# Interaction sums of a recommendation tower: another order of the products, 31 slabs of sums instead of 32

### What does this kernel compute?

```python
def _cin_layer(x_prev, x0, W, b):
    return jnp.einsum('bik,bjk,hij->bhk', x_prev, x0, W) + b[None, :, None]
# inputs: e [2048, 26, 32]; W1 [128, 26, 26]; W2 [128, 128, 26]
x1 = _cin_layer(inputs, inputs, W1, b1)
x2 = _cin_layer(x1, inputs, W2, b2)
res = jnp.concatenate([x1, x2], axis=1)
z = jnp.sum(res, axis=-1)                      # [2048, 256]
h = jnp.concatenate([z, dense_ctx], axis=1)    # [2048, 272]
h = jnp.maximum(h @ W_top1 + b_top1, 0.0)      # 512
h = jnp.maximum(h @ W_top2 + b_top2, 0.0)      # 256
y = h @ W_top3                                 # 1
```

### What was edited?

The 64 sums of pairs X-Y for each of 10 fields C need 640 rows of slabs. Before, six fields filled three slabs and four lay in spare quarters of eight slabs of `rows1`. Now the columns of `rows1` are ordered so that six more slabs have a spare quarter each; three fields fill one slab and half of another, and seven lie in spare quarters (14 slabs in all). The slab count goes from 32 to 31. The half of the slab that has no sums has weights of zero and is read with the rest. `copy_rows0` has six copies for an octet instead of four, the pairs are formed by 15 products for a tile instead of 12 (those of X and Y by nine instead of six), and the terms of the weights are copied by as many more instructions. Two quads of slabs lose their place ahead of the terms (`V_AHEAD`) and take their own terms slab by slab.

```diff
-SQUARES = ((X, 0, ((F - X, 1, 1),)), (C, 0, ((X, 1, 1),)))
-NEIGHBOURS = ((X, 1, (((F - X) // 2, 2, 2),)), (C, 1, ((X // 2, 2, 2),)))
-THIRDS = ((X, 2, ((4, 4, 4), (2, 1, 0))), (C, 2, ((2, 4, 4), (2, 1, 0))))
-FOURTHS = ((X, 3, ((4, 4, 4), (2, 1, 0))), (C, 3, ((2, 4, 4), (2, 1, 0))))
-OCTS = tuple((lo, 4, ((4, 1, 0), (4, 0, 1))) for lo in (X, Y, C))
-LAST2 = ((C, 8, ((8, 1, 0), (2, 0, 1))),)
+RUNS = ((LO1 + 1, X, X, ((2, 3, 8, 8), (3, 1, 1, 1))),
+        (LO1 + 7, X, X + 1, ((2, 1, 8, 8),)),
+        (LO1 + 9, C, C, ((10, 1, 1, 1),)),
+        (LO1 + 19, C, C + 1, ((5, 1, 2, 2),)),
+        (LO1 + 24, C, C + 2, ((2, 2, 4, 4), (2, 1, 1, 0))),
+        (LO1 + 28, C, C + 3, ((2, 2, 4, 4), (2, 1, 1, 0))),
+        (BLOCK_X, X, X + 2, ((4, HALF, 4, 4), (2, 1, 1, 0))),
+        (BLOCK_X + 2, X, X + 3, ((4, HALF, 4, 4), (2, 1, 1, 0))),
+        (BLOCK_X + 4, X, X + 4, ((4, 8, 1, 0), (4, 1, 0, 1))),
+        (BLOCK_X + 36, Y, Y + 4, ((4, 8, 1, 0), (4, 1, 0, 1))),
+        (BLOCK_X + 8, X + 4, X + 4, ((2, 32, 8, 8), (4, 1, 1, 1))),
+        (BLOCK_X + 24, X + 3, X + 3, ((2, 32, 8, 8),)),
+        (BLOCK_X + 25, X + 2, X + 3, ((2, 32, 8, 8), (3, 1, 2, 2))),
+        (BLOCK_C, C, C + 4, ((4, 4, 1, 0), (4, 1, 0, 1))),
+        (BLOCK_C + 16, C, C + 8, ((8, 2, 1, 0), (2, 1, 0, 1))))
...
-XH = 3
-SPLIT, SPARE = XYR // 2, 3 * P // 4
+QUAD = 32
+SPLIT = XYR // 2
+SPARE_AT = ((1, X, 0, 3, 3), (2, Y, 1, 3, 3), (3, C, 0, 6, 4), (3, C + 4, 1, 6, 4))
+XYC_AT = ((0, 0, 0, 2), (0, XYR, 2, 1))
...
-S_G = S_XYC + XH
+S_G = S_XYC + 2
...
+    w[XYR:P, S_XYC + 1] = 0.0
...
-        SLABS = [*range(S_1 + 1 + X, NS), *range(S_1 + 1, S_1 + 1 + X), *range(S_XYC, S_G), S_1, S_XY, S_G]
+        SLABS = [S_1 + 1 + j for lo, hi in ((X + 3, Y), (Y + 3, F), (X, X + 3), (Y, Y + 3), (C, X)) for j in range(lo, hi)]
+        FIRST_SPARE = S_1 + 1 + X
+        SLABS += [*range(S_XYC, S_G), S_1, S_XY, S_G]
...
-        V_AHEAD = range(6)
+        V_AHEAD = (0, 1, 4, 5)
...
         def term_xys(copy, role, xyc, js):
-            for h in range(2):
-                term_xy(copy, role, xyc, h * XH, (h + 1) * XH, X, Y, h * XYR)
-            for h in range(2):
-                ins = term_xy(copy, role, js[:, h * SPARED:(h + 1) * SPARED], 2 * XH, X, X + 4 * h, X + 4 * h + 4, SPARE)
+            for k, at, c, n in XYC_AT:
+                term_xy(copy, role, xyc[:, k:k + n], c, n, X, Y, at)
+            for q, j, h, c, n in SPARE_AT:
+                ins = term_xy(copy, role, js[:, j:j + n], c, n, X + 4 * h, X + 4 * h + 4, q * QUAD)
             return ins
...
-                    if not ahead and s > S_1:
-                        pe.matmul(to, SP[:, S_1, :], w2_sb[:, s - S_1 - 1, :], start=True, stop=False)
...
+                    if not ahead and X <= j < X + 3:
+                        pe.matmul(to, own[:, 0, :], w2_sb[:, j, :], start=True, stop=False)
+                        pe.matmul(to, own[:, 3, :], w2_sb[:, 3 + j - X, :], start=False, stop=False)
...
                 for n, s in enumerate(SLABS):
-                    if s == S_1 + 1:
+                    if s == FIRST_SPARE:
                         for r in range(2):
                             pe.wait_ge(s_e0[r], OCT // 2 * (t + 1) + FREE)
...
-            term_runs(act_copy, 0, SP_J, RUNS_XY)
+            term_runs(act_copy, 0, SP_J, RUNS_XY).then_inc(s_runs[0], 1)
+            act.wait_ge(s_runs[0], 1)
             term_xys(act_copy, 0, SP_XYC, SP_J).then_inc(s_terms[0], 1)
...
                 sums = rows0(o)[0:XYR]
-                act.activation(To[0:XYR, u, o, S_XY:S_G], sums[:, 0:1 + XH], ACT.Copy)
-                act.activation(To[XYR:P, u, o, S_XYC:S_G], sums[:, 1 + XH:1 + 2 * XH], ACT.Copy)
+                act.activation(To[0:XYR, u, o, S_XY:S_G], sums[:, 0:S_G], ACT.Copy)
+                act.activation(To[XYR:P, u, o, S_XYC:S_XYC + 1], sums[:, S_G:S_G + 1], ACT.Copy)
                 for k in range(2):
                     act.wait_ge(s_e1[k], OCT * t + o + 1 + FREE)
-                for h in range(2):
-                    spared = S_1 + 1 + h * SPARED
-                    ins = act.activation(To[SPARE:P, u, o, spared:spared + SPARED],
-                                         sums[h * SPLIT:(h + 1) * SPLIT, 1 + 2 * XH:N0], ACT.Copy)
+                for q, j, h, c, n in SPARE_AT:
+                    ins = act.activation(To[q * QUAD:(q + 1) * QUAD, u, o, S_1 + 1 + j:S_1 + 1 + j + n],
+                                         sums[h * SPLIT:(h + 1) * SPLIT, 1 + c:1 + c + n], ACT.Copy)
                 ins.then_inc(s_e0[o % 2], 1)
```

More of the change, by code:

```diff
@@ L67 @@
 C_ONE = XYR + F
[L70 to L77, removed]
-SQUARES = ((X, 0, ((F - X, 1, 1),)), (C, 0, ((X, 1, 1),)))
-NEIGHBOURS = ((X, 1, (((F - X) // 2, 2, 2),)), (C, 1, ((X // 2, 2, 2),)))
-THIRDS = ((X, 2, ((4, 4, 4), (2, 1, 0))), (C, 2, ((2, 4, 4), (2, 1, 0))))
-FOURTHS = ((X, 3, ((4, 4, 4), (2, 1, 0))), (C, 3, ((2, 4, 4), (2, 1, 0))))
-OCTS = tuple((lo, 4, ((4, 1, 0), (4, 0, 1))) for lo in (X, Y, C))
-LAST2 = ((C, 8, ((8, 1, 0), (2, 0, 1))),)
+LO1 = C_ONE
+BLOCK_X, BLOCK_C, HALF = LO1 + 32, LO1 + 96, 16
+RUNS = ((LO1 + 1, X, X, ((2, 3, 8, 8), (3, 1, 1, 1))),
[13 more added lines that the diff above has]
+        (BLOCK_C + 16, C, C + 8, ((8, 2, 1, 0), (2, 1, 0, 1))))
+NQ = LO1 + 128
 assert (C, X, Y, F) == (0, 10, 18, 26)
-RUNS, NQ = pair_runs(C_ONE + 1, (SQUARES, NEIGHBOURS, THIRDS, FOURTHS, OCTS, LAST2))
 def run_pairs(c, l, m, dims):
[L91 to L96, removed]
+    for i in itertools.product(*(range(d[0]) for d in dims)):
+        yield tuple(at + sum(a * d[k] for a, d in zip(i, dims)) for k, at in ((1, c), (2, l), (3, m)))
+assert sorted(c for run in RUNS for c, _, _ in run_pairs(*run)) == list(range(LO1 + 1, NQ))
+HI1 = NQ
 R0, R1 = XYR + NF, HI1 - LO1
@@ L107, in field_columns @@
     return slice(field_column(lo), field_column(lo) + hi - lo)
-XH = 3
-SPLIT, SPARE = XYR // 2, 3 * P // 4
-SPARED = X - 2 * XH
-assert 2 * SPARED == 8
+QUAD = 32
+SPLIT = XYR // 2
+SPARE_AT = ((1, X, 0, 3, 3), (2, Y, 1, 3, 3), (3, C, 0, 6, 4), (3, C + 4, 1, 6, 4))
+XYC_AT = ((0, 0, 0, 2), (0, XYR, 2, 1))
+C_SPARE = 8
 NG = (P - XYR) // NF
@@ L189, in weight_scale @@
     w[0, S_1 + 1:S_1 + N1] = 1.0
+    spares = {(q, j) for q, j0, _, _, n in SPARE_AT for j in range(j0, j0 + n)}
     row = {(l, m): c - LO1 for run in RUNS for c, l, m in run_pairs(*run)}
@@ L193, in weight_scale @@
         for j in range(F):
-            others = {tuple(sorted((l, j))), tuple(sorted((m, j)))} - {(l, m)}
-            if all(row.get(p, P) > r for p in others):
+            taken = lambda p, k: ((row[p] // QUAD, k) in spares, row[p])
+            others = [(p, k) for p, k in ((tuple(sorted((l, j))), m), (tuple(sorted((m, j))), l))
+                      if p in row and p != (l, m)]
+            if all(taken(p, k) > taken((l, m), j) for p, k in others):
                 w[r, S_1 + 1 + j] = 1.0 / {1: 6, 2: 2, 3: 1}[len({l, m, j})]
-    spare = w[SPARE:P, S_1 + 1:S_1 + 1 + 2 * SPARED]
-    assert not spare.any()
-    spare[:] = 1.0
+    for q, j in spares:
+        spare = w[q * QUAD:(q + 1) * QUAD, S_1 + 1 + j]
+        assert not spare.any()
+        spare[:] = 1.0
+    w[XYR:P, S_XYC + 1] = 0.0
     return w
@@ L252, in dlrm_program @@
         SM = one_hot_f32[:, 0:F * P].rearrange("p (j x) -> p j x", x=P)
-        SM_XY = T[:, F:F + XH, 0:P]
-        own = sb("own_weights", [P, 5, P])
+        SM_XY = T[:, F:F + S_G - S_XYC, 0:P]
+        own = sb("own_weights", [P, 9, P])
         one_hot0 = sb("first_one_hot", [LR, chunks_of(FIRST[-1])[-1] + 1, P], BF16)
@@ L313, in dlrm_program @@
         s_v1c = [sem("v1_copied_by_act"), sem("v1_copied_by_dve")]
+        s_runs = [sem("group_terms_copied_by_act"), sem("group_terms_copied_by_dve")]
         s_terms = [sem("weight_terms_copied_by_act"), sem("weight_terms_copied_by_dve")]
@@ L345, in dlrm_program @@
         HALVES = 2 * OCT
-        SLABS = [*range(S_1 + 1 + X, NS), *range(S_1 + 1, S_1 + 1 + X), *range(S_XYC, S_G), S_1, S_XY, S_G]
+        SLABS = [S_1 + 1 + j for lo, hi in ((X + 3, Y), (Y + 3, F), (X, X + 3), (Y, Y + 3), (C, X)) for j in range(lo, hi)]
+        FIRST_SPARE = S_1 + 1 + X
+        SLABS += [*range(S_XYC, S_G), S_1, S_XY, S_G]
+        QUADS_OF = [list(range(S_1 + 1 + j, S_1 + 5 + j)) for j in (X + 4, Y + 4, X, Y, C, C + 4)]
+        QUADS_OF += [[S_1 + 9, S_1 + 10, S_XYC, S_XYC + 1], [S_1, S_XY, S_G]]
+        assert sorted(sum(QUADS_OF, [])) == sorted(SLABS) == list(range(NS))
         Z2_SLABS = NS - 3
-        QUADS = -(-NS // 4)
+        QUADS = len(QUADS_OF)
         W_BANKS = (2, 3, 4, 5, 0, 1, 4, 5)
-        V_AHEAD = range(6)
+        V_AHEAD = (0, 1, 4, 5)
         V_DVE = (4, 5, 6, 7)
@@ L362, in pair_columns @@
         def pair_columns(slab, at, dims):
-            ks = tuple(d[0] for d in dims)
-            return strided(slab, at, [[math.prod(ks[i + 1:]), k] for i, k in enumerate(ks)])
+            return strided(slab, at, [[cs, n] for n, cs, _, _ in dims])
```

(84 more changed lines are left out.)

### Where does the old version spend its time?

One profiled execution on the slowest core, in us unless ns is written; L12 is line 12 of the kernel. 1 busy time (PEld: TensorE's weight loads), 2 busy tenths in 40 slices (PEclk: granted clock), 3 DMA queues, 4 the chain that ended last, 5 costly groups with the idle time before them and its releaser, 6 DMA issues.

```text
span 463.7 us, 11533 instructions
## 1 busy us (share of the span) xinstructions
PE 449.3 (97%) x4512; PEld 430.4 (93%) x4512; DVE 324.1 (70%) x449; ACT 304.9 (66%) x789; POOL 314.3 (68%) x328
## 2 busy tenths in 40 slices
PE   5999987999999999999999999999999999999997
PEld 4879987999999999999999999999999999999996
DVE  4579999694959495967879495949697695955000
ACT  4578745857666775858576666768585756676552
POOL 5787777777777777777777777777777777770000
PEclk9999997999999999999999999999999999999999
DMA  9662121211212120212112021202021121010000
GB/s 209 149 155 41 16 55 13 42 28 22 49 17 53 13 55 13 54 13 43 25 20 47 15 52 13 55 13 54 13 54 13 21 47 17 16 15 9 1 9 0
DMA packets 27303, 17.95 MB, mean 39 GB/s; under 512 B 11481, under 2 KB 24976, under 8 KB 27280
## 3 DMA queue, kind: packets, MB, share of 16 engines
q1 hardware_dynamic: 14688, 12.10, 10.0%
q0 software_dynamic: 10368, 5.33, 8.7%
q10 hardware_dynamic: 2224, 0.21, 0.4%
HBM read 15.81 MB, written 0.01 MB: 34 GB/s over the span
## 4 chain that ended last, share of the span: by engine, by line
PE 87%; DVE 8%; ACT 3%; DMA 1%; issue 1%; DVEq 0%; ACTq 0%
PE bank L610 24%; PE bank L652 23%; PE bank L596 15%; PE bank L624 7%; PE bank L680 6%; PE bank L670 3%; PE bank L671 3%; PE bank L552 2%; DVE one_hot_sb L991 2%; ACT sums_sb L805 1%; DVE products_sb L1049 1%; PE bank L549 1%; DVE blockdiag_sb L985 1%; PE bank L688 1%; PE bank L672 1%; PE bank L553 1%
## 5 line engine op out<-in xcount | busy, mean ns | idle before, releaser
L524 POOL DMA_INDIRECT embedding_sb<-tbl,idx_all_sb x324 | 314.1, 969 | 102.0 <-issue 98.4
L652 PE MATMUL bank<-sums_sb,shared_sb 128*128 128x128 f32 x1024 | 118.2, 276 | 0.0
L652 PEld LDWEIGHTS bank<-sums_sb,shared_sb 128*128 128x128 f32 x1024 | 115.6, 192 | 2.6 <-issue 2.6
L991 DVE TENSOR_TENSOR one_hot_sb<-lookup_ids_sb,bank 125x2048 bf16<-125x2048 int32 (+1 forms) x30 | 115.1, 3878 | 0.0
L855 ACT ACTIVATE sums_sb<-bank 128x432 f32<-128x432 f32 x128 | 67.9, 530 | 50.7 <-PE bank L610 48.6
L610 PE MATMUL bank<-blockdiag_sb,shared_sb 128*128 128x108 f32 x512 | 66.2, 284 | 0.0
L610 PE MATMUL bank<-blockdiag_sb,products_sb 128*128 128x108 f32 x512 | 64.5, 279 | 0.0
L610 PEld LDWEIGHTS bank<-blockdiag_sb,shared_sb 128*128 128x128 f32 x512 | 61.4, 196 | 0.0
L610 PEld LDWEIGHTS bank<-blockdiag_sb,products_sb 128*128 128x128 f32 x512 | 59.7, 192 | 0.0
L869 ACT ACTIVATE blockdiag_sb<-shared_sb 32x256 f32<-32x256 f32 (+1 forms) x96 | 43.6, 454 | 8.2 <-DVE shared_sb L1031 7.0
L596 PEld LDWEIGHTS bank<-blockdiag_sb,shared_sb 128*80 128x80 f32 x512 | 42.3, 157 | 6.4 <-issue 5.2
(11 more groups left out here) (97 smaller groups left out, 492.3 us busy)
## 6 DMA issues: line engine op xcount, KB each, us to landing
lookup_ids_sb<-ids_lookup SPq DMA_DIRECT2D x15, 384.0 KB, 3.6
embedding_sb<-tbl,idx_all_sb POOLq DMA_INDIRECT x324, 2.4
w_top_sb<-w_top_in SPq DMA_DIRECT2D x2, 512.0 KB
sums_sb<-gram_sb SPq DMA_DIRECT2D x64, 16.0 KB
sums_sb<-w2t SPq DMA_DIRECT2D x1, 640.0 KB, 9.7
blockdiag_sb<-tbl SPq DMA_DIRECT2D x4, 156.2 KB
sums_sb<-w2t SPq DMA_DIRECT2D x1, 512.0 KB, 8.2
sums_sb<-gram_sb SPq DMA_DIRECT2D x32, 8.0 KB
```

Of the source, the lines that this page charges most:

```text
L524: pool.indirect_dma_start(out=E[u][:, f * K:(f + 1) * K], out_offset=None, in_=tables[f], in_offset=bass.IndirectOffsetOnAxis(ap=idx_all[: ...
L652: mm = pe.matmul(z, V[rows, s, :], T[rows, s, COLS[u]], start=n in (0, Z2_SLABS), stop=n in (Z2_SLABS - 1, NS - 1))
L991: dve.tensor_tensor(one_hot[:, c:c + m * n, :].rearrange("p (f c) b -> p f c b", f=m), ids_sb[u][0:LR, i:i + m, :].unsqueeze(2).broadcast_ ...
```

### What were the times without the change?

| | before |
|---|---|
| median of 3 runs | 468.0 us (465.63 to 470.57) |
| profiled execution, its own time | 465.46 us |
| its span | 463.7 us |
| granted TensorE clock, mean | 0.993 |
| TensorE busy | 449.3 us (97%) |
| VectorE busy | 324.1 us (70%) |
| ScalarE busy | 304.9 us (66%) |
| TensorE in the chain that ended last | 87% |
| TensorE idle ahead of L596, all behind ScalarE's fill of `blockdiag_sb` (L869) | 4.6 us |

### What did the forecast say?

From about 70 us on TensorE was taken to bound the kernel, with the other engines waiting for it. Sum: 3.5 us off its loop less 1.8 us of longer start, 1.7 us saved, 466.3 us, range 464.0 to 468.8 us.

### Did it help?

Run time went down by 1.1%.

| | before | after |
|---|---|---|
| median, same chip | 467.75 us (465.63 to 470.57, 6 runs) | 462.68 us (461.97 to 463.65, 6 runs) |
| ratio, 95% interval | | 0.9891 [0.9863, 0.9919] |
| ratio on another chip (12 and 7 runs) | | 0.9925 [0.9896, 0.9954] |
| profiled execution, its own time | 465.46 us | 461.97 us |
| its span | 463.7 us | 460.1 us |

The kernel became 1.1% faster in the first comparison, 5.1 us by the medians, and 0.75% on another chip, 3.5 us.

The account below looks back on a forecast made before the run.

Parts of the forecast that it names:

- 3.5 us off TensorE's loop: From about 70 us on, one slab less in each of fifteen tiles: 15 x 0.231 = 3.5 us leave the path.
- a start longer by 1.8 us: Up to 70 us, on the chain through ScalarE's copies and VectorE to the second tile's products: grows by about 1.8 us.
- the zero half of the slab costs nothing extra: In TensorE's loop: reading the half-filled slab in all its rows costs no more than any other slab, 0.231 us.
- Five more ScalarE copies and the wait between them: On the start's chain, copies of the weight terms: 1.0 us for the copies, about 0.2 us for the wait.
- Three more VectorE products in each of two tiles: On the start's chain: these products add 0.9 us, at 0.4 to 0.5 us a tile.
- One slab less to scale: On the start's chain: returns 0.3 us.
- TensorE's terms that are no longer done ahead: At the start: about 3 us of TensorE work that should hide in front of VectorE's scaling.
- The room that the forecast saw at the end of a tile: ScalarE's fill ends at 221.69 us, slabs at 224.16 us: 2.5 us of room, less the shorter slab run, still holds.

### Why was the forecast wrong: a start priced twice too dear, and a time before that held a longer low clock?

The forecast was 1.7 us saved (468.0 to 466.3 us): 3.5 us off TensorE's loop, given back in part by a start longer by 1.8 us. Measured were 5.1 us on one chip (0.9891) and 3.5 us on another (0.9925).

**The main cause of the gain is one float32 product less on TensorE in each of 16 tiles, 15 of them on the path.** With that product alone left out of the kernel before the time fell by 3.3 us (ratio 0.9929); with one product put back into the kernel after the gain was gone (1.0005). This term of the sum, 15 x 0.231 = 3.5 us, was right, and so was the claim that the zero half of the slab costs nothing extra: 31 slabs take 7.15 us where 32 took 7.38, 0.231 us each in both.

**The first step that failed is the start's growth of 1.8 us: it is 0.8 us.** From the end of TensorE's first products of the weights, which the change does not touch, to the fill of the second tile's operands it is 47.9 to 48.0 us in three traces with the old start and 48.8 us in five with the new one. Its terms, read from the first chain before and after:

- Five more ScalarE copies and the wait between them were put at 1.2 us. The stretch of copies grew from 4.87 us (10 copies) to 5.35 us (15 copies, as many elements), so by 0.48 us, under 0.1 us a copy. The forecast took the fixed part of a copy's own duration, 0.2 us, from the durations of two lengths. But copies that follow one another overlap: the ten copies' durations add up to 6.46 us (3 of 941, 3 of 574, 2 of 530, 2 of 428 ns) in a stretch of 4.87 us, an overlap of 0.18 us for each of nine pairs. What a further short copy costs is read from the stretch, not from the duration. The Trainium skill, "ScalarE: Activation LUTs", section "What ACT_TABLE_LOAD costs", says that consecutive ACTIVATEs overlap by about 93 ns. This trace agrees in direction, with 0.18 us a pair by the profile's durations, and of the 0.2 us of fixed duration 0.1 us was left to pay.
- Three more VectorE products in each of two tiles were put at 0.9 us and cost 0.6 (2.78 to 3.09 us in the first tile, 2.78 to 3.08 in the second). One slab less to scale gave back 0.26 us, as forecast. TensorE's terms that are no longer done ahead do not show in the chain, as forecast.

In the first trace after only 0.15 us of the 0.8 is seen, by luck: the first products ended 0.70 us earlier than before (21.34 against 22.03 us), because TensorE's matmuls doubled their pace at about 9.2 us instead of 10.6. In a second trace of the same kernel they ended at 22.81 us, so this does not belong to the change.

**The second step that failed is the time that the forecast started from.** It took 468.0 us for the kernel before and put at nothing that some of its executions hold a longer stretch of low clock than others; 468.0 us is one of these. After some 5 us with little work TensorE begins the second tile at a granted clock of about 0.50 (1.2 GHz). The clock came back at 78.9 us in both traces of the kernel before, and at 83.3 us in a traced execution of that kernel without one slab's product, which took 2.2 us more than its median. Of 54 executions of the kernel before the 30 that took up to 465.9 us have a mean granted clock of 0.992 or 0.993, and of the 24 that took 467.2 us and more 23 have 0.985 to 0.989. The medians of the two groups are 2.8 us apart. The kernel after had 0.992 or 0.993 in all 13 executions. So of the 5.1 us some 2.7 us are that five of six runs before were long ones, and of the 3.5 us on the second chip 1.5 us that six of 12 were. At the same clock the second chip gives 1.8 us (465.0 to 463.2 us). That this is next to the forecast's 1.7 is luck in part: the slab gave 3.3 us, and all the rest of the change cost 1.1 us at the same clock (the kernel after with one product put back). Between these 2.2 us and the 1.8 us nothing here decides. Why the kernel after never showed the longer low clock stays open. Its start alone does not prevent it: with three more slabs and one gather a tile left out as well, two of four executions had 0.989.

The Trainium skill, "TensorE: Matmul & The Clock Gate", section "What's actually happening", says that how many matmuls run cold differs from run to run of one kernel. The two traces of the kernel after agree: the clock came back at 77.4 us in one and at 80.3 us in the other, 5.0 and 6.5 us after the second tile's first sums.

**The room that the forecast saw at the end of a tile held in one trace and was used up in the other.** The forecast held that ScalarE's fill was done 2.5 us ahead of the slabs' end and that the loop would keep that room. The fill waits for VectorE's transposes and these for GpSimd's gathers, which run at their own pace whatever TensorE does. In both first traces GpSimd never waits for another engine after the start; the groups by line between 90 and 415 us (xcount, busy us and mean ns, idle us ahead) before:

```profile
L524 POOL DMA_INDIRECT embedding_sb<-tbl,idx_all_sb x259 | 247.6, 956 | 78.9 <-issue 78.9
```

and the same view after:

```profile
L538 POOL DMA_INDIRECT embedding_sb<-tbl,idx_all_sb x258 | 247.7, 960 | 78.6 <-issue 78.6
```

That is 0.96 us and 0.30 us between, 1.261 us each before and 1.265 after, and 20 of them make 25.2 us a tile before and 25.3 us after. TensorE needed 25.45 us a tile before and needs 25.23 us after where it does not wait. In the first trace after, whose loop began early (the second tile's slabs at 88.97 us), TensorE ran into the gathers: the fill was ready 0.07 us ahead of its use, the mean of 13 tiles is 25.256 us, and about 0.4 us of the gain was lost. In the second trace, with these slabs at 91.09 us, 1.65 us of room was left at the same place and a tile takes 25.226 us. The kernel after stands at this second limit: with three more slabs left out, 10 us less for TensorE, it took 462.9 us, no faster, and TensorE waited 7.3 us for the fill in the loop; with one gather a tile left out as well it took 453.2 us.

The sum of the first two traces: +0.15 us at the start (+0.84 by the change, -0.70 by the earlier first products), -0.78 us by the clock in the second tile, -2.67 us in the 14 tiles from its slabs to the last tile's (447.59 to 444.29 us, less the 0.63 us by which they began earlier), and -0.22 us in the last run of slabs; together -3.5 us of the 3.6. The second trace after, without the two favours of the first, is 1.9 us shorter than the one before: +1.59 us at the start (0.81 by the change, 0.78 by later first products), -0.10 us in the second tile, -3.12 us in the 14 tiles and -0.27 us behind them.

### What carries over to other kernels?

Price a short instruction that is added to a row of others by how the length of the whole row changes with their number, not by the fixed part of one instruction's duration; here the second was twice the first. Before a step comes off the busiest engine, compare the pace per tile of every engine that never waits, GpSimd's gathers included: here they stood at 25.2 us a tile under TensorE's 25.45 us, so that one slab was worth its time and three more were worth nothing. Room seen at one place of one tile is not room for the loop if what ends there is paced by something else. Before a gain of 1% is forecast or told, set executions of the same granted clock beside one another: here executions of both groups, mixed half and half, made 3.5 us out of 1.8 us on one chip.

### What did the runs show of the hardware?

- A gather of 128 rows of 128 bytes kept GpSimd busy for 0.96 us with 0.30 us between two, 1.26 to 1.27 us each in all traces, whether TensorE ran 28 or 32 products a tile.
- The return of the granted clock from 0.50 to 1.00 after the pause ahead of the second tile came at about 77, 79 and 83 us in traces whose second tile began within about 0.5 us of each other (72.37, 72.22 and 72.74 us).
- The mean granted clock of one execution tells its length: in the kernel before 0.992 or 0.993 went with 464.4 to 465.9 us and 0.985 to 0.989 with 467.3 us and more, in 53 of 54 executions.
- Ten ScalarE copies in a row whose durations add up to 6.46 us took 4.87 us; fifteen with as many elements took 5.35 us.
- A copy of 32x96 out of PSUM took ScalarE 240 ns and one of 32x128 266 ns: a third more elements for a tenth more time.
